# Spreading the 26 score units of the last-but-one attention turn over ten steps

**Profile.** How to read it: one execution, slowest core, us unless ns; L and a number is a source line. 1 busy time by engine, 2 the same in 40 slices (tenths; PEclk the granted TensorE clock), 3 DMA queues, 4 the chain that set the end, 5 groups by cost and what they waited for, 6 DMA issues and landing times.

```text
span 1240.0 us, 22071 instructions
## 1 busy us (share of the span) xinstructions
PE 1219.2 (98%) x8074; PEld 856.6 (69%) x8074; DVE 815.8 (66%) x1927; ACT 608.6 (49%) x954; POOL 382.9 (31%) x567
## 2 busy tenths in 40 slices
PE   9999999999999989999999999999989999999999
PEld 7988888888888866444444444444436999888997
DVE  6665665665565488899998989899943444444442
ACT  6455352625253332667666766667666223332222
POOL 3243332423231423232222222233223223332223
PEclk9999999999999999999999999999999999999999
DMA  8020120202020474856665555563021121111100
GB/s 306 1 85 32 55 64 23 65 21 86 1 85 6 109 154 71 134 103 98 99 104 105 87 89 89 97 104 71 23 63 47 46 54 35 47 40 38 49 18 17
DMA packets 85940, 87.45 MB, mean 71 GB/s; under 512 B 16444, under 2 KB 68668, under 8 KB 85564
## 3 DMA queue, kind: packets, MB, share of 16 engines
q1 hardware_dynamic: 85736, 86.02, 32.0%
q10 hardware_dynamic: 96, 0.01, 0.0%
HBM read 51.75 MB, written 33.84 MB: 69 GB/s over the span
## 4 chain that ended last, share of the span: by engine, by line
PE 92%; DVE 2%; ACT 2%; issue 2%; POOL 1%; DMA 1%; SPq 0%; ACTq 0%; POOLq 0%; DVEq 0%
PE big L547 29%; PE bank L576 15%; PE bank L547 12%; PE bank L1851 12%; PE bank L1817 11%; PE big L1836 11%; PE bank L507 1%; PE bank L1814 1%; ACT PT L1253 1%; PE bank L1859 0%; DVE part_mx L1518 0%; DVE X L1434 0%; SPq L801 0%; DVE xn L497 0%; PE big L528 0%
## 5 line engine op out<-in xcount | busy, mean ns | idle before, releaser
L1253 ACT ACTIVATE PT<-big 128x1024 f32<-128x1024 f32 (+3 forms) x384 | 296.5, 810 | 135.9 <-PE big L1836 134.5
L1518 DVE TENSOR_REDUCE part_mx<-bank 128x1 f32<-128x512 f32 (+2 forms) x518 | 328.6, 685 | 37.3 <-PE bank L1817 36.4
L612 ACT ACTIVATE silu<-big 128x512 f32<-128x512 f32 x127 | 75.9, 598 | 270.4 <-PE big L547 252.6
L1817 PE MATMUL bank<-K,Q 96*128 96x128 bf16 (+2 forms) x1280 | 197.1, 262 | 2.0 <-DVE part_mx L1518 1.0
L1836 PE MATMUL big<-Q,K 99*128 99x512 bf16 (+3 forms) x768 | 187.5, 327 | 6.6 <-ACT PT L1253 4.8
L1043 POOL TENSOR_SCALAR_AFFINE_SELECT PT<-PT 128x256 f32<-128x256 f32 x256 | 103.2, 406 | 291.1 <-ACT PT L1253 287.7
L1817 PEld LDWEIGHTS bank<-K,Q 96*128 96x128 bf16 x1280 | 96.6, 97 | 113.6 <-DVE part_mx L1518 53.0
L1851 PE MATMUL bank<-PT,Vg 128*32 128x512 f32 (+3 forms) x1536 | 163.6, 498 | 0.5 <-POOL PT L1043 0.2
L576 PE MATMUL bank<-wd_h,gT_h 128*128 128x256 f32 x512 | 147.2, 287 | 0.4 <-POOL gT_l L699 0.4
L576 PE MATMUL bank<-wd_h,gT_l 128*128 128x256 f32 x512 | 144.2, 282 | 0.0
L576 PE MATMUL bank<-wd_l,gT_h 128*128 128x256 f32 x512 | 144.1, 281 | 0.0
(11 more groups left out here) (243 smaller groups left out, 2144.8 us busy)
## 6 DMA issues: line engine op xcount, KB each, us to landing
Q<-q_parts SPq DMA_DIRECT2D x192, 64.0 KB, 4.8
K<-k_parts SPq DMA_DIRECT2D x96, 128.0 KB, 5.1
v_groups<-va SPq DMA_DIRECT2D x32, 256.0 KB, 2.4
Vg<-v_groups SPq DMA_DIRECT2D x16, 512.0 KB, 7.7
o_groups<-Osb SPq DMA_DIRECT2D x32, 256.0 KB, 2.4
o_in<-o_groups SPq DMA_DIRECT2D x128, 32.0 KB, 1.8
o_in<-o_sums SPq DMA_DIRECT2D x128, 32.0 KB, 1.8
X<-in_x SPq DMA_DIRECT2D x7, 512.0 KB, 9.8
```

Source lines behind the costliest of these rows:

```text
L612: act.activation(silu[:, j % 2, :], up_bank(f, c, j)[0], ACT.Silu).then_inc(f.silu_done.sem, 1)
L1253: act.activation(PT[:, h0:h0 + 2, 0:w], st[:, :, 0:w], ACT.Exp, scale=SCALE).then_inc(p_done.sem, 1)
L1518: dve.tensor_reduce(part_mx[:, g % 2, col:col + (nh - 1) * CT + 1:CT, slot], s, AX.X, ALU.max).then_inc(ring_free.sem, 1)
L1817: last = pe.matmul(s[:, j * nk * P:(j + 1) * nk * P], Q[g][0:PARTS, qt // CT, h0 + j, qt % CT * P:(qt % CT + 1) * P], K[g][0:PARTS, h0 + j ...
```

**Starting point.**

- median of 3 runs: 1242.0 us (1240.9 to 1242.01)
- the profiled execution's own time: 1241.75 us
- its span in the trace: 1240.0 us
- TensorE busy: 1219.2 us (98%)
- VectorE busy: 815.8 us (66%)
- ScalarE busy: 608.6 us (49%)
- GpSimd busy: 382.9 us (31%)
- granted TensorE clock: full in all 40 slices

**Reference program.**

```python
scores = jnp.einsum('bhqd,bhkd->bhqk', qh, kh) * hd ** (-0.5)
scores = jnp.where(causal, scores, jnp.float32(-1000000000.0))
attn = jax.nn.softmax(scores, axis=-1)
out = jnp.einsum('bhqk,bhkd->bhqd', attn, vh)
...
x = x + 0.5 * _L0_ffn_ref(_layernorm(x, axis=-1), ...)
x = x + _L0_attn_ref(_layernorm(x, axis=-1), ...)
x = x + 0.5 * _L0_ffn_ref(_layernorm(x, axis=-1), ...)
```

**Change tried.** Only the order that `timeline` returns for the turn with 26 units is another. Before, a unit of that turn went out whenever the model found the ring free. Now a unit is held back while the share of units dealt is ahead of 1.25 times the share of the steps walked, plus the lead of 100 columns. The transpose of the row maxima that followed the last unit at once is put two entries of the walk later. The turns with 36 units keep their order, as does the last.

```diff
-        early = walk2 and next2 and (dealt * width > all1 * (walked + LEAD)
-                                     or len(walk2) > 1 and len(walk1) - units <= KEEP)
+        pace = 1 if next2 else 1.25
+        early = walk2 and next1 and (dealt * width > all1 * (pace * walked + LEAD)
+                                     or next2 and len(walk2) > 1 and len(walk1) - units <= KEEP)
         if units < len(walk1) and not early and (not walk2 or ring[-RING] <= t or ready > ring[-RING]):
             ahead, u = walk1[units]
...
             if units == min(NU - NU0 + RING, len(walk1)):
-                walk2.insert(0, ("maxrows", 1, 1))
+                walk2.insert(0 if next2 else min(2, len(walk2)), ("maxrows", 1, 1))
```

**Estimate beforehand.** The prediction took TensorE to bound the kernel. Waits of 0.33, 1.13, 0.17 and 0.63 us, together 2.26, less some 0.2 for a rest, gave -2.1 us: 1239.9 us, range 1238.9 to 1241.6.

**Outcome.** New time over old: 0.9981, so close to no change.

| | before | after |
|---|---|---|
| median of 16 runs each, us | 1242.44 (1240.77 to 1243.68) | 1239.82 (1238.06 to 1241.64) |
| ratio after to before | | 0.9981, 95% interval 0.9974 to 0.9987 |
| profiled execution: own time, span, us | 1241.75, 1240.0 | 1241.4, 1239.6 |

The change makes the kernel faster by 0.19%, or 2.4 us (1242.44 us times 0.0019; the interval is 1.6 to 3.2 us).

The account below looks back on a forecast made before the run.

Parts of the forecast that it names:

- TensorE bounds this stretch and an idle microsecond reaches the end: Last-but-one turn: TensorE is busy without a gap until there, at full clock, so each idle microsecond removed shortens the kernel.
- the ring's wait: TensorE's idling for the ring in the last-but-one turn, 0.33 us, predicted to go.
- the transpose's: TensorE's wait for the row maxima ahead of their transpose in the last-but-one turn, 1.13 us, predicted to go.
- the tenth step's waits: TensorE's waits for exponentials in the last-but-one turn, 0.17 and 0.63 us, predicted to go.
- the twelfth step's: Waits for exponentials at the last-but-one turn's end, 0.48 and 0.23 us, predicted to stay since no units are left there.
- The size, 2.1 us: Predicted gain in the last-but-one turn: 2.26 us of waits removed, less some 0.2 us.
- a rest of the transpose's wait: Part of the wait ahead of the transpose expected to remain, some 0.2 us by estimate, taken off the gain.
- the ceiling: The last-but-one turn's whole idling, 2.97 us, claimed as the most that can be won.
- the bound of 0.2%: Limit of 2.5 us that the forecast lay near; chances: faster 0.36, the same 0.56, slower 0.08.
- what follows has room: Behind the turn: sums divided by 914.58 us, taken up by ScalarE at 917.32, so a 2 us shift does no harm.
- the fourth step of the last turn: Where the transposed maxima were said to be first wanted, so that a shift of 2 us has room.
- The feared price of spreading: Held-back units leave first steps waiting for exponentials: seven waits up to 0.63 us, 4.4 us, giving 1244.3 us; slower 0.08.

**Why the prediction was right, and where its sum was short.**

**The cause.** The kernel became faster by 2.4 us (ratio 0.9981, interval 0.9974 to 0.9987) because TensorE idles less in the second half of the last-but-one attention turn, 0.71 us by the trace's idle column where it was 2.97: that turn took 28.86 us before and 26.17 us after, 2.69 us less, and everything behind it up to the feed-forward part took 28.96 us in both traces. Two kinds of waits went: those of steps that had no units of maxima left beside them, and that of the transpose of the row maxima, which asked for them before VectorE had reduced them. With the units spread but the transpose left directly behind the last one, the turn took 27.31 us and the kernel gained 1.4 us; with the transpose alone moved and the units dealt early, the turn took 27.46 us and the kernel gained 1.6 us. Neither half is the whole.

**That TensorE bounds this stretch and an idle microsecond reaches the end:** right. For the change, its two halves alone, units dealt up to the twelfth step, and twelve units left for the turn's end, the change of turn and last turn by the trace (-2.69, -1.55, -1.41, -1.17, +5.17 us) and the measured time (-2.4, -1.4, -1.6, -0.7, +5.2 us) agree within the intervals, which are 1.6 to 3.5 us wide. From the feed-forward matmul behind the core to the end all six traces take 295.7 to 296.5 us. That TensorE is busy without a gap until then was not quite so: before the change it waits 1.69 us for exponentials near 493 us, too, in code that the change leaves alone.

**That the ring's wait, the transpose's and the tenth step's waits go (0.33, 1.13, 0.17, 0.63 us) and the twelfth step's stay (0.48, 0.23 us):** right; the twelfth step's are the only waits that the trace of the changed kernel marks in the turn. They do stay for want of units: with units dealt up to the twelfth step they vanished.

**The size, 2.1 us:** short of the trace's 2.69 by 0.6 us, from two terms. First, 2.26 us was a sum of the idle column, and that column understates what a wait costs. The timeline shows a matmul longer than the distance to the next one in an unbroken row, by some 0.16 us for scores and 0.07 us for a `pv`: a pair of 512 columns is shown as 0.60 us, and what follows it starts 0.44 us after it. A wait begins where the shown length ends, so what overlaps is missing from it. Before the change these three stood ahead of the ring's wait, the transpose and the tenth step:

```profile
900.88 0.60 PE L1836 MATMUL big<-Q,K 99*128 99x512 bf16 x2
...
905.55 0.40 PE L1817 MATMUL bank<-K,Q 96*128 96x128 bf16 x4
...
908.14 0.64 PE L1851 MATMUL bank<-PT,Vg 128*32 128x256 f32 x8
```

By starts, the transpose (907.07 us) came 1.52 us after a unit that another can follow after 0.22, 1.30 us lost where the column has 1.13. Likewise the ring cost 0.49 for 0.33 and the tenth step 0.24 and 0.80 for 0.17 and 0.63, in all 2.83 us for 2.26. The trace gave 2.69 of them; the 0.14 us between, short stalls below what the timeline marks, were not traced one by one. The Trainium skill, "TensorE: Matmul & The Clock Gate", section "Single matmul latency", puts the constant part of a matmul's latency at 166 ns at the full clock, and its section "Back-to-back issue gap" gives the gap of an isolated matmul there as N / 2.4 + 2.5 ns for N columns, 216 ns for 512. The starts agree with the second, at 0.44 us for a pair of 512; with the first only the scores do (0.16 us), the `pv` does not (0.07 us), and as the shown end of a matmul is modelled, the loss is to be read from starts alone. The same shortfall was in the ceiling: the turn's idling was 3.77 us by starts, not 2.97, and with units dealt up to the twelfth step the turn shrank by 3.42 us. Second, 0.2 us were taken off for a rest of the transpose's wait, and there was none: the transpose followed the `pv` at that `pv`'s own distance of 1.00 us, because VectorE had the maxima reduced at 909.60 us, 0.22 us before the transpose began. That the time itself, 1239.82 us, came out 0.08 us from the forecast of 1239.9 is luck: the forecast started from a median of 1242.0 us in three runs, and the sixteen have 1242.44. At 0.19% the gain lies just under the bound of 0.2% that the forecast named, and the interval, 0.13 to 0.26%, does not settle the side.

**That what follows has room:** right for a shift of 2.7 us, not for any. The divided sums were ready 1.09 us before ScalarE took them, where it had been 2.74. And the room of the transpose is not only the fourth step of the last turn, as was argued: GpSimd's program order has it split the transposed maxima ahead of that turn's masks. With the transpose put at the turn's very end a cast of this split and the two masks behind it ran beside two instructions of VectorE and took 1.95 us longer than elsewhere, TensorE waited 1.99 us for a mask, and 2.25 us of gain went: 0.89 to the wait, beyond the shorter waits whose place it took, and 1.37 to the output projection, which ran at half the clock behind it.

**The feared price of spreading, waits for exponentials in the first steps:** it did not come; the trace marks none there. Even with twelve of the 26 units held back to the turn's end, the two waits of the first steps were 0.22 us for a mask and 0.31 us for exponentials.

**What to carry to other kernels.**

When a filler stream runs dry before the steps that it fills, spread it over them; but count what a wait costs by the starts of the matmuls around it, not by the idle column. A result that one engine hands round through others wants to be asked for late enough for the engine that makes it and early enough for every in-order queue behind it: here two entries late won 1.1 us, and at the end of the turn it lost 2.25 us, by a wait for GpSimd and the half clock behind it. Before a small gain is read from two spans, compare the same stretch in both traces: here the spans differ by 0.4 us and the stretch by 2.7.

**What the runs showed of the hardware.**

- In these traces GpSimd's instructions took longer where VectorE ran, at the same time, one that reads two SBUF tensors. In the changed kernel the two masks at the last turn's start took 0.88 and 0.78 us beside VectorE's division of 913.51 to 915.07 us. In the kernel before, where the division had ended 0.21 us ahead of them, they took 0.41 us each. That is the 0.50 us wait for POOL shown in the profile after. With the transpose at the turn's end a cast took 1.31 us beside the same division, and 1.31 again with twelve units left for the end, where the 32 casts of the changed kernel took 0.28; two masks took 0.89 and 0.85 us beside the subtraction that follows the division. No run moved VectorE's work alone, so the cause is read from what ran at the same time. The Trainium skill, "GPSIMD Engine Reference", section "1. Specifications", says that GpSimd shares its SBUF interfaces with VectorE and meets contention from instructions with two SBUF inputs; the traces agree, with 0.37 to 0.48 us more for a mask and 1.03 us more for the cast.
- In the traces TensorE's granted clock fell from 2.4 to 1.2 GHz behind a single wait of 1.99 us, with the transpose at the turn's end (granted 1.00 in 916 to 918 us, 0.82 in 918 to 920, 0.50 in 920 to 922, 1.00 again in 924 to 928). It also fell where, with twelve units left for the turn's end, TensorE went at VectorE's pace with gaps of 0.15 to 0.62 us (1.00 in 912 to 916 us, 0.65 in 916 to 918, 0.50 in 918 to 925, 1.00 again in 927 to 930). With the waits of 0.17 to 1.13 us in the last-but-one turn of the kernel before it stayed full. The length of a wait alone does not tell: ahead of the same scores near 493 us the kernel before waited 1.69 us and the changed one 1.70 us, and the clock stayed full in the one execution and fell to 0.50 in the other.
- The runs of one kernel differ along with the clock: the five runs of the changed kernel with a mean granted clock of 0.999 or 1.000 took 1238.1 to 1239.0 us, the four at 0.996 took 1240.6 to 1241.6. The profiled execution is one of the latter, with the half clock at 494 to 498 us; that of the kernel before held the full clock, as 2 of its 27 later runs did by their mean of 1.000. Those two took 1241.3 and 1241.7 us, the changed kernel's three at 1.000 took 1238.5 to 1238.7, so at the same clock the gain is 2.6 to 3.2 us, near the trace's 2.69.
